# A decoder layer on one core: output projection folded into the value weights, probabilities transposed in float32

## The chip, the cores and the metric

One core of a Trainium2 chip runs the whole layer. The metric is device time in microseconds (us). The kernel before takes 1218.3 us, the median of three runs (1213.98 to 1219.08).

## The reference, cut to what matters

The layer is self-attention, cross-attention and a mixture-of-experts feed-forward net, each behind a layer norm and with a residual addition, on 2048 rows of width 256. The change touches the first of the three:

```python
x = x + attn(layernorm(x))                      # x: [1, 2048, 256]
def attn(x):
    q, k, v = split(x @ W_qkv + b_qkv, 3)       # W_qkv: [256, 768]
    scores = einsum('bqd,bkd->bqk', q, k) / 16  # one head of width 256
    p = softmax(scores)
    return (p @ v) @ W_out + b_out              # W_out: [256, 256]
```

As the rows of p sum to one, (p @ (h Wv + bv)) Wout + bout equals p @ (h (Wv Wout)) + (bv Wout + bout). Both kernels divide by the row sum after the product with the values.

## The kernel before, in words

Rows stand on the 128 partitions: 16 tiles of 128 rows, and four chunks of 512. Products that need float32 accuracy are made in bf16 from two parts, a high part (the value rounded to bf16) and a low part (what the rounding left): three passes, high by high, high by low, low by high. The order of the work is written out by hand: each engine has its own program and semaphores tie them; there is no planner.

First, SyncE issues the loads of x, of the weights (`w_qkv`, `b_qk`, two rows of `b_rows`: the four early ones, `s_w`) and of later inputs (line 1619 on).

`qkv_phase` (line 152): VectorE takes layer-norm statistics (L128, L131, L133), GpSimd the power -0.5 (L141), VectorE the normalised rows `xn` (L148). TensorE transposes a chunk of them in float32 into PSUM tile `p_t` (L259), ScalarE casts it to the high part (L235), VectorE subtracts for the low part (L197), TensorE projects: queries and keys per 128 columns into `p_qk` (L272, four outputs of six matmuls a chunk), values into `p_v` (L281). ScalarE and VectorE split these again into high (L243, L248) and low parts (L186, L192). The weights are split once (L238 ScalarE, L210 VectorE). VectorE runs all sixteen normalising instructions before its first `low` (L184). GpSimd adds the output bias to the residual x, one chunk at a time (L226), as soon as the early weights are there and the chunk is normalised.

`self_attention_phase` (line 285), for each of the 16 row tiles: four score chunks of 512 columns into `p_s` (L325), their maxima (L401, L403, L405), exponentials with row sums on ScalarE (L465) into the float32 tile `p32`; VectorE splits that in SBUF into `pp` high (L412) and low (L414), for four column groups; TensorE transposes both parts of a group in bf16 into `p_pt` (L336, eight transposes), ScalarE copies them to `ppT` (L471), TensorE multiplies with the values into `p_o` (L347, twelve matmuls a group). VectorE divides by the row sum and adds the value bias (L420); TensorE transposes that context (L363), ScalarE copies it (L476), TensorE multiplies with the output weights in float32 (L369), VectorE adds to the residual (L431). TensorE runs tile i's scores, the weighing of tile i-1, and the transposes and projection of tile i-2 interleaved; tiles 0 and 1 stand outside a hardware loop of 14 trips, in which TensorE's order is:

```python
scores(i, range(NC - 1)); transposes(i - 1, 0); scores(i, (NC - 1,))
context_T(i - 2)
for g in range(NC):                 # weigh(i - 1)
    if g + 1 < NC:
        transposes(i - 1, g + 1)
    values(i - 1, g)
project(i - 2)
```

A barrier ends each stage. Cross-attention and the experts follow and are not touched.

## Time and profile before

| what | value |
|---|---|
| median of three runs | 1218.3 us (1213.98 to 1219.08) |
| profiled execution, its own time | 1224.0 us |
| its span, first to last instruction | 1222.2 us |
| TensorE busy in the span | 1116.3 us, 91% |
| VectorE, ScalarE, GpSimd busy | 65%, 41%, 23% |
| mean granted TensorE clock | 0.955 of full speed |

Every row below is from this one profiled execution. Times are us from the span's start unless marked ns. A busy share is a mean over stages with different limits, so it is read stage by stage. PE is TensorE's matmuls (transposes too), PEld its weight loads, DVE VectorE, ACT ScalarE, POOL GpSimd. Matmuls are pipelined and their ends are modelled: the distance from one group's start to the next group's start is what they cost. The bracket behind a timeline line is the engine's idle time ahead of it and what ended it.

### The profile page before, as it was taken

What the parts mean: (1) busy time and instruction counts of PE and PEld (TensorE: products, weight loads), DVE (VectorE), ACT (ScalarE), POOL (GpSimd) and SP (SyncE); (2) the same over time, 40 slices, a digit from 0 to 9 for tenths busy, and PEclk for the clock granted to TensorE, in tenths of its full rate; (3) what the DMA queues carried; (4) which work ended last, traced back from release to release, by engine and by line L of the source; (5) the groups of instructions that cost most, each with busy time, mean ns of one, the idle gap of its engine ahead of it and who ended that gap; (6) DMA issues with size and microseconds to landing.
All of it is one profiled execution on the core that took longest, in us unless ns stands there. A gap on an engine that the chain in (4) does not pass through costs nothing. (4 is left out here: it accounts for less than half of the span.)

```text
span 1222.2 us, 23172 instructions
## 1 busy us (share of the span) xinstructions
PE 1116.3 (91%) x8541; PEld 702.2 (57%) x8542; DVE 791.0 (65%) x1570; ACT 504.4 (41%) x664; POOL 276.0 (23%) x300
## 2 busy tenths in 40 slices
PE   3889999998859999999999999988999999999992
PEld 1456776776522333333333333268988888888981
DVE  5666666665859988888888887037645444444454
ACT  2344554553311466666666666833112112211220
POOL 3200000001400325345152233524640000000046
PEclk9899999999975999999999999987999999999997
DMA  6050000000295722854391422203951111111124
GB/s 200 1 199 1 0 0 0 0 0 27 84 179 113 131 71 83 136 153 139 39 203 64 139 69 71 69 1 143 426 183 45 51 43 51 44 51 45 42 83 142
DMA packets 59087, 107.54 MB, mean 88 GB/s; under 512 B 5965, under 2 KB 47886, under 8 KB 55950
## 3 DMA queue, kind: packets, MB, share of 16 engines
q1 hardware_dynamic: 55950, 98.26, 28.4%
q0 software_dynamic: 3072, 8.39, 2.1%
q8 instruction: 43, 0.70, 0.2%
q14 instruction: 22, 0.18, 0.0%
HBM read 64.30 MB, written 42.34 MB: 87 GB/s over the span
## 5 line engine op out<-in xcount | busy, mean ns | idle before, releaser
L872 DVE TENSOR_REDUCE mx_part<-p_ring 128x1 f32<-128x512 f32 (+4 forms) x640 | 334.1, 577 | 53.8 <-PE p_ring L771 35.0
L826 ACT ACTIVATE pw<-p_st 128x1024 f32<-128x1024 f32 (+4 forms) x296 | 258.1, 918 | 170.5 <-PE p_st L742 169.6
L771 PE MATMUL p_ring<-ks,qs 96*128 96x512 bf16 (+4 forms) x640 | 202.1, 357 | 20.9 <-DMA qs<-q_parts 12.7
L771 PEld LDWEIGHTS p_ring<-ks,qs 96*128 96x128 bf16 x640 | 59.1, 98 | 188.9 <-DVE mx_part L872 139.1
L742 PE MATMUL p_st<-qs,ks 98*128 98x512 bf16 (+4 forms) x592 | 159.2, 356 | 3.7 <-DMA qs<-neg_rows 1.9
L1457 ACT ACTIVATE h<-p_h 128x1024 f32<-128x1024 f32 x52 | 53.2, 1023 | 233.9 <-PE p_h L1072 233.9
L759 PE MATMUL p_acc<-pw,vg 128*32 128x512 f32 (+4 forms) x1184 | 142.9, 555 | 3.6 <-POOL pw L840 3.1
L1072 PE MATMUL p_h<-xT,w_sb 128*128 128x256 bf16 x1104 | 126.2, 275 | 1.6 <-DVE xT L1469 0.4
L1085 PE MATMUL p_y<-w_sb,xhl 128*128 x1104 | 124.3, 273 | 0.0
L1072 PEld LDWEIGHTS p_h<-xT,w_sb 128*128 x1104 | 108.0, 99 | 17.6 <-issue 4.5
L1085 PEld LDWEIGHTS p_y<-w_sb,xhl 128*128 128x128 bf16 x1104 | 107.1, 98 | 12.0
L471 ACT COPY ppT<-p_pt 128x1024 bf16<-128x1024 bf16 x64 | 64.8, 1012 | 88.2 <-PE p_pt L336 84.1
L1477 DVE CAST xhl<-h 128x1024 bf16<-128x1024 f32 x52 | 36.5, 702 | 92.8 <-ACT h L1457 92.8
L1382 POOL DMA_INDIRECT w_sb<-y_slots,slot_idx x32 | 32.2, 1005 | 280.9 <-DMA y_slots<-ysb 271.5
L840 POOL TENSOR_SCALAR_AFFINE_SELECT pw<-pw 128x512 f32<-128x512 f32 (+1 forms) x52 | 32.9, 634 | 275.9 <-ACT pw L826 275.9
L325 PE MATMUL p_s<-qk 128*128 128x512 bf16 x384 | 89.6, 384 | 4.6 <-ACTq L458 2.7
L347 PE MATMUL p_o<-vv,ppT 128*128 128x256 bf16 x768 | 92.2, 273 | 0.0
L851 POOL TENSOR_TENSOR w_shared<-xhl,w_shared 128x512 bf16<-128x512 f32 x72 | 83.3, 1157 | 5.9
L742 PEld LDWEIGHTS p_st<-qs,ks 98*128 98x128 bf16 (+1 forms) x592 | 52.5, 99 | 53.9 <-ACT pw L826 18.1
L347 PEld LDWEIGHTS p_o<-vv,ppT 128*128 128x128 bf16 x768 | 71.9, 98 | 9.4
L141 POOL TENSOR_TENSOR rstd<-var_eps,neg_half 128x4 f32<-128x4 f32 x12 | 14.3, 1190 | 278.9 <-DVE var_eps L133 278.9
L1479 DVE TENSOR_TENSOR xhl<-h,xhl 128x1024 bf16<-128x1024 f32 x52 | 63.7, 1225 | 1.8
(159 smaller groups left out, 1338.0 us busy)
## 6 DMA issues: line engine op xcount, KB each, us to landing
w_img<-w_shared SPq DMA_DIRECT2D x16, 1024.0 KB, 5.0
w_sb<-w_img SPq DMA_DIRECT2D x8, 2048.0 KB, 25.3
xhl<-in_L_ffn_routed_up SPq DMA_DIRECT2D x8, 1024.0 KB, 8.1
xhl<-in_L_ffn_routed_down SPq DMA_DIRECT2D x8, 1024.0 KB, 7.6
xb<-x_slots SPq DMA_DIRECT2D x26, 256.0 KB, 2.7
x_slots<-zeros SPq DMA_DIRECT2D x23, 256.0 KB, 3.3
y_slots<-ysb SPq DMA_DIRECT2D x23, 256.0 KB, 2.2
ks<-k_parts SPq DMA_DIRECT2D x24, 208.0 KB, 7.7
```

Of the source, the lines that this page charges most:

```text
L325: last = pe.matmul(p_s[:, c, :], qk[a][:, k, ds(i * P, P)], qk[b][:, KC + k, c * CH:(c + 1) * CH], start=(n == 0), stop=(n == 3 * KC - 1))
L347: last = pe.matmul(p_o[:], ppT[:, g, a, b * P:(b + 1) * P], vv[w][:, kt * D:(kt + 1) * D], start=(kt == 0 and n == 0), stop=(kt == NT - 1 ...
L471: a.copy(ppT[:, g].rearrange("p r n -> p (r n)"), p_t[:, g % 2, :]).then_inc(s_pt, 1)
L742: last = pe.matmul(p_st[0:keys[j], pair, h, off:CH], ks[:, g % 2, hh * KT + j * P:hh * KT + j * P + keys[j]], qs[:, g % 2, hh * T + c * CH ...
L759: last = pe.matmul(p_acc[32 * hh:32 * hh + 32, off:CH], vg[0:keys[j], g % 2, j, hh, :], pw[0:keys[j], n % PRING, hh, off:CH], start=(j == ...
L771: last = pe.matmul(bank[:, 0:w], qs[0:STACK, g % 2, h * T + i * P:h * T + (i + 1) * P], ks[0:STACK, g % 2, h * KT + k0:h * KT + k0 + w], s ...
L826: a.activation(pw[0:keys[j], n % PRING, 2 * pair:2 * pair + 2, off:CH], p_st[0:keys[j], pair, :, off:CH], ACT.Exp, scale=1.0 / 4.0).then_i ...
L851: g.tensor_tensor(whl[:, r, 1, cols], w32[:, r, cols], whl[:, r, 0, cols], ALU.subtract).then_inc(s_wlo, 1)
L872: v.reduce_max(mx_part[:, h * TPC + i % TPC, k0 // CH:k0 // CH + 1], bank[:, 0:w], AX_X).then_inc(s_taken, 1)
L1072: last = pe.matmul(p_h[:, f * rows:(f + 1) * rows], w[:, ds(w0 + UP + (wp * KC + k) * F + f * P, P)], xT[:, (xp * KC + k) * rows:(xp * KC ...
L1085: last = pe.matmul(p_y[:, a, 0:D], hT[:, hp, f * rows + a * P:f * rows + (a + 1) * P], w[:, ds(w0 + DOWN + (wp * NF + f) * D, D)], start=( ...
L1479: v.tensor_tensor(hT[:, r, 1, half], h32[:, half], hT[:, r, 0, half], ALU.subtract).then_inc(s_hl, 1)
```

## The change: what it does

It computes Wv Wout and bv Wout + bout on the chip, in the first stage. Four float32 transposes of Wv (`value_transposes`) and six float32 matmuls (`value_out_products`, between the second and the third output of the first chunk) go to TensorE; ScalarE and VectorE split the product into the value columns of the weights. VectorE makes the new bias row in `low_wvo`, within its first `low`, and GpSimd's additions (L226 before) wait for it. The output weights become one of the four early loads, one bias row leaves, and the bias columns take in the value bias.

In self-attention the normalised context, its transposes, its copy and the output projection are gone: one instruction multiplies the weighed values by the inverse row sum and adds the residual (`add`). The probabilities are transposed in float32, four transposes a group, without a split ahead of them; ScalarE casts the high part out of PSUM (`high`), VectorE subtracts for the low part out of PSUM (`low`). The value product has two buffers. The loop is written out for all tiles.

```diff
+                def low_wvo():
+                    v.wait_ge(s_voh, 1)
+                    v.tensor_tensor(whl[:, 1, :, 2 * D:], p_v[:, 2:4, :], whl[:, 0, :, 2 * D:], ALU.subtract).then_inc(s_vol, 1)
+                    v.tensor_tensor(m.b_rows[:], p_v[:, 0, :], m.b_rows[:], ALU.add).then_inc(s_br, 1)
                 def low(c):
                     for k in range(2 * KC):
+                        if c == 0 and k == 2:
+                            low_wvo()
...
-                        v.tensor_tensor(whl[:, 1], m.w_qkv[:], whl[:, 0], ALU.subtract).then_inc(s_wl, 1)
+                        v.tensor_tensor(whl[:, 1, :, 0:2 * D], m.w_qkv[:, :, 0:2 * D], whl[:, 0, :, 0:2 * D],
+                                        ALU.subtract).then_inc(s_wl, 1)
+                        v.tensor_copy(bvb[:], m.b_qk[:, 2 * KC:3 * KC, None].to_broadcast([P, KC, P])).then_inc(s_bv, 1)
...
-                g.wait_ge(m.s_w, 16 * m.EARLY)
+                g.wait_ge(s_br, 1)
...
-                a.copy(whl[:, 0], m.w_qkv[:]).then_inc(s_wh, 1)
+                a.copy(whl[:, 0, :, 0:2 * D], m.w_qkv[:, :, 0:2 * D]).then_inc(s_wh, 1)
                 copy_xnT(0)
+                a.wait_ge(s_vt, 1)
+                a.copy(wvT[:], p_v[:, 0:2, :]).then_inc(s_vT, 1)
                 for c in range(NC):
                     for k in range(2 * KC):
+                        if c == 0 and k == 2:
+                            a.wait_ge(s_vo, 1)
+                            a.copy(whl[:, 0, :, 2 * D:], p_v[:, 2:4, :]).then_inc(s_voh, 1)
...
+                def value_transposes():
+                    pe.wait_ge(m.s_w, 16 * m.EARLY)
+                    for jb in range(KC):
+                        for ib in range(KC):
+                            last = pe.transpose(p_v[:, jb, ib * P:(ib + 1) * P],
+                                                m.w_qkv[:, ib, 2 * D + jb * P:2 * D + (jb + 1) * P], m.ident[:])
+                    last.then_inc(s_vt, 1)
+                def value_out_products():
+                    pe.wait_ge(s_vT, 1)
+                    for ib in range(KC):
+                        for jb in range(KC):
+                            pe.matmul(p_v[:, 2 + ib, :], wvT[:, jb, ib * P:(ib + 1) * P], m.w_out[:, jb, :],
+                                      start=(jb == 0), stop=(jb == KC - 1))
+                    pe.wait_ge(s_bv, 1)
+                    for jb in range(KC):
+                        last = pe.matmul(p_v[:, 0, :], bvb[:, jb, :], m.w_out[:, jb, :],
+                                         start=(jb == 0), stop=(jb == KC - 1))
+                    last.then_inc(s_vo, 1)
...
+                value_transposes()
...
+                        if c == 0 and n == 2:
+                            value_out_products()
...
+                    else:
+                        pe.wait_ge(s_vol, 1)
+                        pe.wait_ge(s_br, 1)
...
-        p_t = m.pb("p_pt", [P, 2, 2 * TPC * P], BF16, st)
-        p_o = m.pb("p_o", [P, D], F32, st)
-        p_y = m.pb("p_y", [P, 2, D], F32, st)
+        p_t = m.pb("p_pt", [P, 2, TPC * P], F32, st)
+        p_o = m.pb("p_o", [P, 2, CH], F32, st)
...
                 def transposes(i, g):
-                    pe.wait_ge(s_split, NC + i * NC + g + 1)
-                    pe.wait_ge(s_pt, i * NC + g + 1)
-                    for r in range(2):
-                        for b in range(TPC):
-                            last = pe.transpose(p_t[:, g % 2, (r * TPC + b) * P:(r * TPC + b + 1) * P],
-                                                pp[r][:, g * CH + b * P:g * CH + (b + 1) * P], m.identb[:])
+                    n = i * NC + g
+                    pe.wait_ge(s_exp, n + 1)
+                    if n >= 2:
+                        pe.wait_ge(s_pl, n - 1)
+                    for b in range(TPC):
+                        last = pe.transpose(p_t[:, g % 2, b * P:(b + 1) * P],
+                                            p32[:, g * CH + b * P:g * CH + (b + 1) * P], m.ident[:])
                     last.then_inc(s_tr, 1)
                 def values(i, g):
-                    pe.wait_ge(s_pt, 2 + i * NC + g + 1)
-                    if g == 0:
-                        pe.wait_ge(s_ctx, i + 1)
+                    pe.wait_ge(s_pl, i * NC + g + 1)
+                    if g == 0 and i >= 2:
+                        pe.wait_ge(s_nrm, i - 1)
                     for b in range(TPC):
                         kt = g * TPC + b
                         for n, (a, w) in enumerate(PASSES):
-                            last = pe.matmul(p_o[:], ppT[:, g, a, b * P:(b + 1) * P],
+                            last = pe.matmul(p_o[:, i % 2, 0:D], ppT[:, g, a, b * P:(b + 1) * P],
                                              vv[w][:, kt * D:(kt + 1) * D],
                                              start=(kt == 0 and n == 0), stop=(kt == NT - 1 and n == 2))
                     last.then_inc(s_pv, 1)
-                def weigh(i):
+                scores(0)
+                for i in range(1, NT + 1):
+                    if i < NT:
+                        scores(i, range(NC - 1))
+                    transposes(i - 1, 0)
+                    if i < NT:
+                        scores(i, (NC - 1,))
                     for g in range(NC):
                         if g + 1 < NC:
-                            transposes(i, g + 1)
-                        values(i, g)
-                def context_T(i):
-                    pe.wait_ge(s_ctx, 1 + i + 1)
-                    pe.wait_ge(s_add, i + 1)
-                    for k in range(KC):
-                        last = pe.transpose(p_y[:, 0, k * P:(k + 1) * P], ctx_n[:, k * P:(k + 1) * P], m.ident[:])
-                    last.then_inc(s_ct, 1)
-                def project(i):
-                    pe.wait_ge(s_ctT, i + 1)
-                    for k in range(KC):
-                        last = pe.matmul(p_y[:, 1, :], ctxT[:, k, :], m.w_out[:, k, :],
-                                         start=(k == 0), stop=(k == KC - 1))
-                    last.then_inc(s_y, 1)
-                scores(0)
-                scores(1, range(NC - 1))
-                transposes(0, 0)
-                scores(1, (NC - 1,))
-                weigh(0)
-                with pe.Fori(2, NT) as i:
-                    scores(i, range(NC - 1))
-                    transposes(i - 1, 0)
-                    scores(i, (NC - 1,))
-                    context_T(i - 2)
-                    weigh(i - 1)
-                    project(i - 2)
-                transposes(NT - 1, 0)
-                context_T(NT - 2)
-                weigh(NT - 1)
-                project(NT - 2)
-                context_T(NT - 1)
-                project(NT - 1)
+                            transposes(i - 1, g + 1)
+                        values(i - 1, g)
...
+                def chunk_max(i, c):
+                    v.wait_ge(s_s, i * NC + c + 1)
+                    v.reduce_max(mx4[:, c:c + 1], p_s[:, c, :], AX_X).then_inc(s_cm, 1)
+                def row_max(i):
+                    v.wait_ge(s_cm, (i + 1) * NC)
+                    v.reduce_max(mx1[:], mx4[:], AX_X).then_inc(s_m1, 1)
+                    v.wait_ge(s_m1, i + 1)
                     v.tensor_scalar(neg_max[:], mx1[:], -SCALE, None, ALU.mult).then_inc(s_max, 1)
-                def split(i):
-                    for g in range(NC):
-                        cols = slice(g * CH, (g + 1) * CH)
-                        v.wait_ge(s_exp, NC + i * NC + g + 1)
-                        v.wait_ge(s_tr, i * NC + g + 1)
-                        v.tensor_copy(pp[0][:, cols], p32[:, cols]).then_inc(s_v, 1)
-                        v.wait_ge(s_v, i * NV + NC + 2 + g)
-                        v.tensor_tensor(pp[1][:, cols], p32[:, cols], pp[0][:, cols], ALU.subtract).then_inc(s_split, 1)
-                def normalise(i):
-                    v.wait_ge(s_pv, NC + i * NC + NC)
-                    v.wait_ge(s_ct, i + 1)
-                    v.scalar_tensor_tensor(out=ctx_n[:], in0=p_o[:], scalar=rsum[:], in1=m.b_rows[:, 0:D],
-                                           op0=ALU.mult, op1=ALU.add).then_inc(s_ctx, 1)
-                def row_sums(i):
-                    v.reduce_sum(sum1[:], sums[:], AX_X).then_inc(s_v, 1)
-                    v.wait_ge(s_v, i * NV + NV)
-                    v.reciprocal(rsum[:], sum1[:]).then_inc(s_rs, 1)
+                def low(i, g):
+                    v.wait_ge(s_ph, i * NC + g + 1)
+                    v.tensor_tensor(ppT[:, g, 1, :], p_t[:, g % 2, :], ppT[:, g, 0, :], ALU.subtract).then_inc(s_pl, 1)
+                def row_sum(i):
+                    v.wait_ge(s_exp, (i + 1) * NC)
+                    v.reduce_sum(sum1[:], sums[:, i % 2, :], AX_X).then_inc(s_sum, 1)
+                    v.wait_ge(s_sum, i + 1)
+                    v.reciprocal(rsum[:, i % 2, :], sum1[:]).then_inc(s_rs, 1)
                 def add(i):
-                    v.wait_ge(s_y, 1 + i + 1)
-                    xs = m.x_res[:, ds(i * D, D)]
-                    v.tensor_tensor(xs, p_y[:, 1, :], xs, ALU.add).then_inc(s_add, 1)
-                s_rs = m.sem("row_sums", st)
-                maxima(0)
-                split(0)
-                row_sums(0)
-                maxima(1)
-                split(1)
-                v.wait_ge(s_rs, 1)
-                normalise(0)
-                v.wait_ge(s_ctx, 2)
-                row_sums(1)
-                with v.Fori(2, NT) as i:
-                    maxima(i)
-                    split(i)
-                    v.wait_ge(s_rs, i)
-                    normalise(i - 1)
-                    v.wait_ge(s_ctx, i + 1)
-                    row_sums(i)
-                    add(i - 2)
-                v.wait_ge(s_rs, NT)
-                normalise(NT - 1)
+                    xs = m.x_res[:, i * D:(i + 1) * D]
+                    v.wait_ge(s_pv, (i + 1) * NC)
+                    v.wait_ge(s_rs, i + 1)
+                    v.scalar_tensor_tensor(out=xs, in0=p_o[:, i % 2, 0:D], scalar=rsum[:, i % 2, :], in1=xs,
+                                           op0=ALU.mult, op1=ALU.add).then_inc(s_nrm, 1)
+                for i in range(NT):
+                    chunk_max(i, 0)
+                    if i >= 2:
+                        add(i - 2)
+                    chunk_max(i, 1)
+                    if i:
+                        row_sum(i - 1)
+                    chunk_max(i, 2)
+                    if i:
+                        low(i - 1, 0)
+                    chunk_max(i, 3)
+                    row_max(i)
+                    if i:
+                        for g in range(1, NC):
+                            low(i - 1, g)
                 add(NT - 2)
+                row_sum(NT - 1)
+                for g in range(NC):
+                    low(NT - 1, g)
                 add(NT - 1)
...
-                def copy_pT(i, g):
-                    a.wait_ge(s_tr, NC + i * NC + g + 1)
-                    a.wait_ge(s_pv, i * NC + g + 1)
-                    a.copy(ppT[:, g].rearrange("p r n -> p (r n)"), p_t[:, g % 2, :]).then_inc(s_pt, 1)
-                def copy_ctxT(i):
-                    a.wait_ge(s_ct, 1 + i + 1)
-                    a.wait_ge(s_y, i + 1)
-                    a.copy(ctxT[:].rearrange("p k n -> p (k n)"), p_y[:, 0, :]).then_inc(s_ctT, 1)
-                def mixed(i):
-                    copy_pT(i - 1, 1)
+                                 scale=SCALE, accum_out=sums[:, i % 2, c:c + 1]).then_inc(s_exp, 1)
+                def high(i, g):
+                    a.wait_ge(s_tr, i * NC + g + 1)
+                    if i:
+                        a.wait_ge(s_pv, (i - 1) * NC + g + 1)
+                    a.copy(ppT[:, g, 0, :], p_t[:, g % 2, :]).then_inc(s_ph, 1)
+                for c in range(NC):
+                    exps(0, c)
+                for i in range(1, NT):
+                    high(i - 1, 0)
+                    high(i - 1, 1)
                     exps(i, 0)
-                    copy_pT(i - 1, 2)
+                    high(i - 1, 2)
                     exps(i, 1)
-                    copy_pT(i - 1, 3)
+                    high(i - 1, 3)
                     exps(i, 2)
                     exps(i, 3)
-                for c in range(NC):
-                    exps(0, c)
-                copy_pT(0, 0)
-                mixed(1)
-                with a.Fori(2, NT) as i:
-                    copy_pT(i - 1, 0)
-                    copy_ctxT(i - 2)
-                    mixed(i)
-                copy_pT(NT - 1, 0)
-                copy_ctxT(NT - 2)
-                for g in range(1, NC):
-                    copy_pT(NT - 1, g)
-                copy_ctxT(NT - 1)
+                for g in range(NC):
+                    high(NT - 1, g)
...
-                    sp.dma_start(b_qk[:], b_qkv[0:2 * D].rearrange("(m p) -> p m", p=P),
+                    sp.dma_start(b_qk[:], b_qkv.rearrange("(m p) -> p m", p=P),
                                  allow_slow_non_contiguous=True).then_inc(m.s_w, 16)
-                    sp.dma_start(b_rows[:, 0:D], b_qkv[2 * D:3 * D].rearrange("(a n) -> a n", a=1).to_broadcast([P, D])
+                    sp.dma_start(w_out[:], W_out.rearrange("(k p) n -> p k n", p=P)).then_inc(m.s_w, 16)
+                    sp.dma_start(b_rows[:], b_out.rearrange("(a n) -> a n", a=1).to_broadcast([P, D])
```

## Rows read from the trace of the kernel before

**Rows 1.** Windows view: stretch, length, busy us (instructions), granted clock, DMA share, GB/s

```profile
39.10:43.60 4.50, 4.45 (x11) 1.64 (x12) 1.88 (x2) 0.69 (x1) 0.00 (x0) 0.50 0.01 4
...
103.92:117.25 13.33, 13.33 (x111) 9.67 (x110) 8.57 (x19) 7.13 (x13) 0.00 (x0) 1.00 0.01 1
```

**Rows 2.** Timeline, TensorE, one tile: start, length, engine, line, operation, count [idle before]

```profile
103.05 1.03 PE L369 MATMUL p_y<-w_out,ctxT 128*128 128x256 f32 x4
...
103.92 4.05 PE L325 MATMUL p_s<-qk 128*128 128x512 bf16 x18
...
108.25 1.46 PE L325 MATMUL p_s<-qk 128*128 128x512 bf16 x6
...
109.55 0.38 PE L363 MATMUL p_y<-ident,ctx_n 128*128 128x128 f32 x2
...
109.76 0.61 PE L336 MATMUL p_pt<-identb,pp 128*128 128x128 bf16 x8
...
110.21 1.47 PE L347 MATMUL p_o<-vv,ppT 128*128 128x256 bf16 x12
...
111.52 0.61 PE L336 MATMUL p_pt<-identb,pp 128*128 128x128 bf16 x8
```

**Rows 3.** Timeline, QKV stage, weight split and the wait at 39.15

```profile
13.73 1.47 ACT L238 CAST w_qkv_hl<-w_qkv 128x1536 bf16<-128x1536 f32 x1
...
17.36 1.75 DVE L210 TENSOR_TENSOR w_qkv_hl<-w_qkv,w_qkv_hl 128x1536 bf16<-128x1536 f32 x1
...
26.56 8.77 DVE L148 TENSOR_SCALAR xn<-x_res,mv,rstd 128x256 f32<-128x256 f32 x8
...
27.81 7.05 POOL L226 TENSOR_TENSOR x_res<-x_res,b_rows 128x1024 f32<-128x1024 f32 x3
...
35.25 2.71 DVE L186 SCALAR_TENSOR_TENSOR qk<-p_qk,b_qk,qk 128x512 bf16<-128x512 f32 x4
35.41 2.34 POOL L226 TENSOR_TENSOR x_res<-x_res,b_rows 128x1024 f32<-128x1024 f32 x1 [0.55 <-DVE xn L148]
...
39.15 7.58 PE L272 MATMUL p_qk<-xnT,w_qkv_hl 128*128 128x512 bf16 x24 [6.09 <-DVE xnT L197]
```

**Rows 4.** Tile xn, 26 to 36 us: count, duration ns min/median/max, starts

```profile
L148 DVE TENSOR_SCALAR xn<-x_res,mv,rstd x8: 400/412/2435, 26.6 to 34.9; 128x256 f32<-128x256 f32 x8
```

**Rows 5.** Timeline, QKV stage, one hand-off from float32 transposes to projections

```profile
55.24 1.04 PE L259 MATMUL p_t<-ident,xn 128*128 128x128 f32 x8
...
56.11 2.78 PE L281 MATMUL p_v<-w_qkv_hl,xnT 128*128 128x256 bf16 x24
...
56.31 1.01 ACT L235 CAST xnT<-p_t 128x1024 bf16<-128x1024 f32 x1 [0.18 <-PE p_t L259]
57.36 1.22 DVE L197 TENSOR_TENSOR xnT<-p_t,xnT 128x1024 bf16<-128x1024 f32 x1 [0.45 <-ACT xnT L235]
...
58.73 1.46 PE L272 MATMUL p_qk<-xnT,w_qkv_hl 128*128 128x512 bf16 x6
```

**Rows 6.** Lines 595 and 612: count, duration ns min/median/max, first and last start us

```profile
L595 ACT CAST parts<-p_m x16: 585/586/607, 296.3 to 351.7; 128x512 bf16<-128x512 f32 x16
...
L612 DVE TENSOR_TENSOR rest<-p_m,parts x16: 676/691/693, 296.9 to 352.5; 128x512 f32<-128x512 f32 x16
```

**Rows 7.** Timeline, VectorE and ScalarE, the same tile

```profile
109.75 0.69 DVE L401 TENSOR_REDUCE mx<-p_s 128x1 f32<-128x512 f32 x1 [1.05 <-PE p_s L325]
...
110.66 0.15 DVE L405 TENSOR_SCALAR neg_max<-mx 128x1 f32<-128x1 f32 x1
...
113.15 0.69 ACT L465 ACTIVATE p<-p_s,neg_max 128x512 f32<-128x512 f32 x1
...
114.00 1.01 ACT L471 COPY ppT<-p_pt 128x1024 bf16<-128x1024 bf16 x1
```

**Rows 8.** Timeline, the last tile of self-attention: its first transposes and last addition

```profile
277.22 0.61 PE L336 MATMUL p_pt<-identb,pp 128*128 128x128 bf16 x8
...
289.73 0.42 DVE L431 TENSOR_TENSOR x_res<-p_y,x_res 128x256 f32<-128x256 f32 x1 [2.18 <-PE p_y L369]
```

More of the change, by code:

```diff
@@ L162, in qkv_phase @@
         p_v = m.pb("p_v", [P, TPC, D], F32, st)
+        wvT = m.sb("wvT", [P, KC, D], F32, st)
+        bvb = m.sb("bvb", [P, KC, P], F32, st)
         s_bias = m.sem("bias_added", st)
+        s_bv, s_vt, s_vT = m.sem("bv_columns", st), m.sem("wv_transposed", st), m.sem("wvT_ready", st)
+        s_vo, s_voh, s_vol = m.sem("wvo_products", st), m.sem("wvo_high", st), m.sem("wvo_low", st)
+        s_br = m.sem("bias_row", st)
         s_ln, s_pow, s_xn = m.sem("ln_stats", st), m.sem("ln_pow", st), m.sem("xn_ready", st)
@@ L290, in self_attention_phase @@
         p32 = m.sb("p32", [P, T], F32, st)
-        pp = [m.sb(f"pp{r}", [P, T], BF16, st) for r in range(2)]
         ppT = m.sb("ppT", [P, NC, 2, TPC * P], BF16, st)
-        ctx_n = m.sb("ctx_n", [P, D], F32, st)
-        ctxT = m.sb("ctxT", [P, KC, P], F32, st)
         mx4 = m.sb("mx4", [P, NC], F32, st)
@@ L297, in self_attention_phase @@
         neg_max = m.sb("neg_max", [P, 1], F32, st)
-        sums = m.sb("sums", [P, NC], F32, st)
+        sums = m.sb("sums", [P, 2, NC], F32, st)
         sum1 = m.sb("sum1", [P, 1], F32, st)
-        rsum = m.sb("rsum", [P, 1], F32, st)
+        rsum = m.sb("rsum", [P, 2, 1], F32, st)
         zeros = m.sb("zeros", [P, RB // P * D], F32, st)
         p_s = m.pb("p_s", [P, NC, CH], F32, st)
-        p_t = m.pb("p_pt", [P, 2, 2 * TPC * P], BF16, st)
-        p_o = m.pb("p_o", [P, D], F32, st)
-        p_y = m.pb("p_y", [P, 2, D], F32, st)
+        p_t = m.pb("p_pt", [P, 2, TPC * P], F32, st)
+        p_o = m.pb("p_o", [P, 2, CH], F32, st)
         s_s, s_max, s_exp = m.sem("scores", st), m.sem("max_ready", st), m.sem("exp_done", st)
-        s_split, s_tr, s_pt = m.sem("split", st), m.sem("p_transposed", st), m.sem("pT_ready", st)
-        s_pv, s_ctx, s_ct = m.sem("pv_done", st), m.sem("ctx_ready", st), m.sem("ctx_transposed", st)
-        s_ctT, s_y, s_add = m.sem("ctxT_ready", st), m.sem("y_ready", st), m.sem("added", st)
-        s_v = m.sem("dve_chain", st)
-        NV = 10
+        s_tr, s_ph, s_pl = m.sem("p_transposed", st), m.sem("pT_high", st), m.sem("pT_low", st)
+        s_pv, s_sum, s_rs = m.sem("pv_done", st), m.sem("row_sum", st), m.sem("row_sum_inverse", st)
+        s_cm, s_m1, s_nrm = m.sem("chunk_maxima", st), m.sem("row_max", st), m.sem("tile_added", st)
         s_zero, s_zs = m.sem("zeroed", st), m.sem("slots_zeroed", st)
@@ L324, in scores @@
                             for k in range(KC):
-                                last = pe.matmul(p_s[:, c, :], qk[a][:, k, ds(i * P, P)],
+                                last = pe.matmul(p_s[:, c, :], qk[a][:, k, i * P:(i + 1) * P],
                                                  qk[b][:, KC + k, c * CH:(c + 1) * CH],
@@ L463, in exps @@
                         a.wait_ge(s_max, i + 1)
-                    a.wait_ge(s_split, i * NC + c + 1)
+                        if i >= 2:
+                            a.wait_ge(s_rs, i - 1)
+                    if i:
+                        a.wait_ge(s_tr, (i - 1) * NC + c + 1)
                     a.activation(p32[:, c * CH:(c + 1) * CH], p_s[:, c, :], ACT.Exp, bias=neg_max[:],
-                                 scale=SCALE, accum_out=sums[:, c:c + 1]).then_inc(s_exp, 1)
-                def copy_pT(i, g):
-                    a.wait_ge(s_tr, NC + i * NC + g + 1)
-                    a.wait_ge(s_pv, i * NC + g + 1)
-                    a.copy(ppT[:, g].rearrange("p r n -> p (r n)"), p_t[:, g % 2, :]).then_inc(s_pt, 1)
@@ L482, in mixed @@
+                for c in range(NC):
[3 more added lines that the diff above has]
+                    high(i - 1, 1)
                     exps(i, 0)
-                    copy_pT(i - 1, 2)
+                    high(i - 1, 2)
                     exps(i, 1)
-                    copy_pT(i - 1, 3)
+                    high(i - 1, 3)
                     exps(i, 2)
                     exps(i, 3)
-                for c in range(NC):
-                    exps(0, c)
@@ L1612, in build @@
         m.s_w, m.s_later = sem("qkv_weights_in"), sem("later_inputs_in")
[L1613 removed]
+        m.EARLY, m.LATER = 4, 5
         with ExitStack() as st:
```

26 lines of the change are left out of this document (5 added, 21 removed).

## The prediction

> **What bounds the kernel now.** The page's busy table comes first (its shares stand in the small table above): TensorE is busy nearly all the span, so a change pays where TensorE waits or where it has instructions less. The chain of waits covers only the last stages, which the change does not touch; so the two stages that it touches, QKV projection and self-attention, are read by stretches and then in the timeline.
>
> Between 103.92 and 117.25 us lies one self-attention tile: TensorE is busy all 13.33 us at a granted clock of 1.00 (the 2.4 GHz level), VectorE 8.57, ScalarE 7.13 [rows 1]. TensorE's stream is the period. Its starts give the parts [rows 2]: a score chunk of six matmuls 1.30 (108.25 to 109.55), eight bf16 transposes 0.45 (109.76 to 110.21), twelve value matmuls 1.31 (110.21 to 111.52), the two context transposes 0.21 (109.55 to 109.76), the four projection matmuls 0.87 (103.05 to 103.92). Four chunks, four transpose groups, four value groups and one each of the rest: 5.20 + 1.80 + 5.24 + 0.21 + 0.87 = 13.32, the period to 0.01, so loop and waits cost nothing now.
>
> In the QKV stage TensorE stands still once: 6.09 us ahead of 39.15, waiting for VectorE's low half of the second chunk's transposed rows [rows 3]. VectorE is late because of the eight normalising instructions at 26.56, which take 8.77 us. Such an instruction takes 0.40 us, three took up to 2.44 [rows 4], and beside them GpSimd runs three bias additions, 7.05 us from 27.81 [rows 3]. So GpSimd's additions hold VectorE up. After that idle time TensorE restarts at a granted clock of 0.50, the 1.2 GHz level [rows 1], and its 24 matmuls take 7.58 us [rows 3], where four chunks at 1.30 are 5.20 and some 5.36 with the last one's end.
>
> **The change in the self-attention stage.** The context transposes (0.21) and the projection (0.87) leave TensorE. The 32 bf16 transposes of a tile become 16 in float32. Eight float32 transposes of the same shape take 0.87 us, from 55.24 to the next group at 56.11 [rows 5], 0.109 each, so a group of four takes 0.44, four groups 1.74 against 1.80. The TensorE work of a tile is then 5.20 + 1.74 + 5.24 = 12.18.
>
> That row can be weighed against a rule. In the Trainium skill, page FP8 and Floating Point Precision, section TensorE Precision Notes, true FP32 is four passes through the array; with it a float32 transpose would be an estimated four times a bf16 one, and the saving would be gone (a rival below). The row bears out a factor of two.
>
> New is the hand-off of one group: transposes, ScalarE's cast of the PSUM tile (high half), VectorE's subtraction (low half), value matmuls. Before, the split stood ahead of the transposes and one ScalarE copy of 1.01 behind them. The same chain of engines stands in the QKV stage [rows 5]: the transposes' modelled end 56.28 lies 0.17 behind the next group's start, ScalarE starts 0.03 later, VectorE 0.04 behind ScalarE's end (57.32 to 57.36), TensorE 0.15 behind VectorE's (58.58 to 58.73). A 128x512 cast out of PSUM takes 0.59, a subtraction of that shape 0.69 [rows 6]. So the hand-off takes 0.17 + 0.03 + 0.59 + 0.04 + 0.69 + 0.15 = 1.67 us. What covers it on TensorE between a group's transposes and its value matmuls: for group 0 a chunk and a transpose group, 1.30 + 0.44 = 1.74; for groups 1 and 2 a value group and a transpose group, 1.75; for group 3 only the value matmuls of group 2, 1.31, as no transposes follow. So group 3 waits 1.67 - 1.31 = 0.36 us in every tile, and the others clear by 0.07 to 0.08, if neither queue is late.
>
> The queues, counted from the tile's first score matmul: three chunks end at 3.90, group 0's transposes at 4.34, the last chunk at 5.64, group 1's transposes at 6.08, then value groups and transposes in turn: group 2's end at 7.83, group 3's at 9.58, each seen 0.17 later. VectorE has finished group 0's subtraction at 5.86; the last chunk's maximum (0.69) and the row operations that end 0.37 behind it (110.44 to 110.81 [rows 7]) bring the row maximum to 6.95, then group 1's subtraction ends at 7.67 and with 0.15 stands at 7.82, against 7.83: no slack. ScalarE's first exponential starts at 6.99 and frees the queue 0.85 later (113.15 to 114.00 [rows 7]) at 7.84; group 2's transposes are seen at 8.00. The second is out at 9.5, ahead of 9.75, where group 3's are seen. VectorE sums to four maxima and four subtractions of 0.69 and some 1.2 of small ones, 6.7 of 12.5; ScalarE to four exponentials of 0.85 and four casts, 5.8. Neither becomes the bound. I take 0.36 of waiting a tile; the ends are 0 (the hand-off hidden) and 0.95 (it is 0.3 longer everywhere, below).
>
> The period is 12.54, 0.79 less. The loop made 14 trips: 11.1 us. The first tile had no projection in it and gains nothing, and pays 0.36. The tail, before 12.93 us from the last tile's first transposes at 277.22 to the end of the last addition at 290.15 [rows 8], becomes: first subtraction done at 1.96, value group at 2.11, three more value groups and two transpose groups with the wait of 0.36, 8.6, one addition of about 0.5: 9.26, or 3.7 less. Together 11.1 - 0.4 + 3.7 = 14.4 us. The loop is written out now; the instructions executed for a tile are the remaining ones, and the bound taken for fetching them is 0 to 3 us over the stage.
>
> **The change in the QKV stage.** GpSimd's additions now wait for the bias row, which VectorE makes in the middle of its first `low`, behind all normalising rows. The rows then take 8 x 0.41 = 3.3 us and end near 29.8 instead of 35.3. Then VectorE does two additions of 0.68 to 0.75, the new subtraction (0.69) and the bias row (about 0.4), so the bias row stands at 32.4; two more and the low half of the transposes (1.21) end at 35.0. TensorE's value matmuls, which now wait for the bias row, run from 32.5 to 35.15 (24 x 0.109). The second chunk's projection starts at 35.15 instead of 39.15, 4.0 us sooner, and as TensorE has no long gap ahead of it, it starts at full clock: another 7.58 - 5.36 = 2.2. Sum 6.2 us, bounds 2 (half of the start and no clock gain) and 7.
>
> GpSimd's four additions (9.4 us from 32.4) now lie beside VectorE's subtractions and additions out of PSUM. Four of these ran beside the fourth GpSimd addition at 35.25, in 2.71 us, none lengthened [rows 3]; and nobody waits for GpSimd before the stage ends some 20 us later. Of the rest of the folded work, the four transposes of Wv (0.9 at half clock) fall into TensorE's wait for the low half; the six float32 products (6 x 0.22 = 1.3) end near 28.3, ahead of VectorE's need at 31.3, and their two ScalarE copies (0.59 each) lie in its gaps. Without that cover they would cost 1.3 at most. VectorE's new broadcast copy is paid by the shorter weight split behind which it stands (1.75 for 1536 columns, now 1024, so 0.58 less) [rows 3]. The early-weight wait takes in the output weights, one bias row leaves, the bias columns grow by half: ScalarE's weight cast ends at 15.20 and is first read at 17.36, 2.2 us of slack [rows 3]. I take zero, bounds -0.5 to 1.
>
> **Sum.** 14.4 + 6.2 = 20.6 us. The profiled execution took 1224.0 (span 1222.2): 1203.4. The median shown is 1218.3, 0.5% lower, and the stages that differ are not known; the same sum off it gives 1197.7, and I say 1198. With every bound the likeliest case spans 1192 to 1204.
>
> **Rivals.** (a) The hand-off is 0.3 us longer in every group. With x for the extra, the groups wait x - 0.07, 0.06, x - 0.14 and 0.50, as each wait gives the next group cover: 2x + 0.35, or 0.95 a tile. The period is 13.13, the stage saves about 14 x 0.20 + 3.0 - 1 = 5, the whole 11: 1207. For it speaks that three of the four groups have under 0.1 us of slack; against it that each link has a row.
> (b) The same mechanism at a greater length is the slower side: place, the wait of the value matmuls on the subtraction; price, 32x over 14 trips, first tile and tail. It eats 20.6 us from x = 0.65, and is slower by 0.5% from x = 0.84, a hand-off of 2.5 us; at x = 1 the time is 1218 + 11 = 1229. A cast queued behind an exponential (0.85) would do that if it struck all four groups; only groups 2 and 3 have one ahead of them.
> (c) GpSimd's additions hold VectorE up in the new place too, and the QKV stage gains nothing: 1204. The four unlengthened additions speak against it.
> (d) Float32 transposes cost four bf16 ones, 0.225: 3.60 a tile, period 14.4, 14 x 1.07 more, tail about 1.9 less, QKV 6.2 less: 1225. The 0.87 for eight speaks against it; this is what the four passes of the page named above would make of it.
>
> **Chances.** Forecast 0.66, (a) 0.14, (c) 0.10, (b) 0.06, (d) 0.02, something that makes no difference 0.02. About 0.5% (6 us, so 1212 to 1224) is what a measurement of this kernel can tell from no change. Faster takes the forecast, (c) and most of (a): 0.87; within 0.5%: 0.06; slower: 0.07. The range is 1189 to 1209, which takes in (a) and (c) and the unknown bounds, and leaves out (b) and (d).
>
> **What would show it.** In the changed kernel: a tile period near 12.5 us with one TensorE wait of about 0.36 ahead of the last value group, released by the subtraction; float32 transpose groups 0.44 apart; the eight normalising rows in 3.3 us with GpSimd's additions behind them; no TensorE gap of several us in the QKV stage and a granted clock of 1.00 from 35 us on. The prediction is wrong if the period is above 13, if more than one value group waits, if the normalising rows or the PSUM subtractions are long, or if a later stage is longer than before by some us.

## The result, and the profile after

The changed kernel takes 1198.1 us, median of four runs (1194.3 to 1201.9), against 1218.4 us (four runs): a ratio of 0.984, with a 95% interval of 0.980 to 0.988. A second measurement, five runs beside the kernel before, gave 1195.3 against 1220.2, a ratio of 0.979 (0.977 to 0.982). The forecast was 1198, and faster.

The profiled execution took 1199.3 us, span 1197.6. These are the starts on TensorE that separate the stages, from the timelines of both kernels:

| first TensorE work of | before | after | gained by then |
|---|---|---|---|
| QKV stage | 17.50 | 17.35 | 0.2 |
| self-attention, scores | 69.36 | 63.09 | 6.3 |
| cross projection | 290.48 | 268.01 | 22.5 |
| cross-attention | 359.3 | 334.8 | 24.5 |
| end of the span | 1222.2 | 1197.6 | 24.6 |

The two stages that the change touches gave 6.1 and 16.2 us (the first counted from its own start; 0.2 us was gained ahead of it), where 6.2 and 14.4 had been forecast. Nothing is given back later.

The windows view of the kernel after answers [rows 1] (stretch, length, busy us of PE, PEld, DVE, ACT and POOL with counts, granted clock, DMA share, GB/s):

```profile
34.00:36.00 2.00, 1.95 (x16) 1.42 (x15) 1.00 (x1) 0.65 (x1) 2.00 (x1) 1.00 0.00 0
...
97.00:109.41 12.41, 12.27 (x89) 8.74 (x89) 6.43 (x13) 5.15 (x12) 0.00 (x0) 1.00 0.01 1
```

The second row is a self-attention tile, whose period is 12.43 us instead of 13.33. TensorE is not quite busy all of it any more, VectorE has fallen from 8.57 to 6.43 and ScalarE from 7.13 to 5.15. The first row is where the kernel before stood still; the granted clock is 1.00 there now.

The timeline of the kernel after around the second chunk's projection answers [rows 3]:

```profile
21.77 4.87 PE L315 MATMUL p_qk<-xnT,w_qkv_hl 128*128 128x512 bf16 x12 [1.60 <-DVE xnT L209]
...
26.41 2.83 DVE L148 TENSOR_SCALAR xn<-x_res,mv,rstd 128x256 f32<-128x256 f32 x8
26.48 1.89 PE L295 MATMUL p_v<-w_out,wvT 128*128 128x256 f32 x8
...
28.20 1.03 PE L299 MATMUL p_v<-w_out,bvb 128*128 128x256 f32 x4
29.07 2.75 PE L315 MATMUL p_qk<-xnT,w_qkv_hl 128*128 128x512 bf16 x12
...
31.07 0.42 DVE L191 TENSOR_TENSOR b_rows<-p_v,b_rows 128x256 f32<-128x256 f32 x1
...
31.57 9.27 POOL L240 TENSOR_TENSOR x_res<-x_res,b_rows 128x1024 f32<-128x1024 f32 x4 [3.75 <-DVE b_rows L191]
31.66 1.04 PE L278 MATMUL p_t<-ident,xn 128*128 128x128 f32 x8
...
32.53 2.78 PE L327 MATMUL p_v<-w_qkv_hl,xnT 128*128 128x256 bf16 x24
...
33.78 1.22 DVE L209 TENSOR_TENSOR xnT<-p_t,xnT 128x1024 bf16<-128x1024 f32 x1 [0.45 <-ACT xnT L249]
...
35.37 5.13 PE L315 MATMUL p_qk<-xnT,w_qkv_hl 128*128 128x512 bf16 x23
```

VectorE's eight normalising instructions take 2.83 us where they took 8.77, GpSimd's four additions come behind them, and the projection that started at 39.15 with the matmuls slow now starts near 35.15 (the trace lacks one of its 24 matmul records) and runs at full rate.

For the tile, a second profile of the same kernel is shown, as its trace has every score matmul. TensorE's timeline, which answers [rows 2]:

```profile
106.27 0.60 PE L378 MATMUL p_pt<-ident,p 128*128 128x128 f32 x4
106.70 3.05 PE L389 MATMUL p_o<-vv,ppT 128*128 128x256 bf16 x24
109.59 4.05 PE L366 MATMUL p_s<-qk 128*128 128x512 bf16 x18
...
122.02 4.05 PE L366 MATMUL p_s<-qk 128*128 128x512 bf16 x18
```

The period is 109.59 to 122.02, 12.43 us. The 24 value matmuls of the last two groups, from 106.70, need 2 x 1.31 = 2.62 us, and the scores start 2.89 us later: 0.27 us of waiting in them. The hand-off behind it, from the first profile, all engines (PEld is the weight load):

```profile
106.08 0.60 PE L378 MATMUL p_pt<-ident,p 128*128 128x128 f32 x4
...
106.52 3.05 PE L389 MATMUL p_o<-vv,ppT 128*128 128x256 bf16 x24
106.72 0.58 ACT L473 CAST ppT<-p_pt 128x512 bf16<-128x512 f32 x1 [0.48 <-PE p_pt L378]
...
107.34 0.69 DVE L420 TENSOR_TENSOR ppT<-p_pt,ppT 128x512 bf16<-128x512 f32 x1 [1.05 <-ACT ppT L473]
...
108.08 1.21 PEld L389 LDWEIGHTS p_o<-vv,ppT 128*128 128x128 bf16 x12 [0.37 <-DVE ppT L420]
```

The last group's transposes end at 106.68, ScalarE casts from 106.72, VectorE subtracts from 107.34 to 108.03, and TensorE's weight load goes on at 108.08 after 0.37 us of idling put down to that subtraction: 1.40 from the transposes' modelled end to the weight load, and some 1.57 from the end of their issue (106.52, where the next group starts).

And the end of the stage, which answers [rows 8]:

```profile
258.61 1.04 PE L378 MATMUL p_pt<-ident,p 128*128 128x128 f32 x8
...
267.20 0.48 DVE L433 SCALAR_TENSOR_TENSOR x_res<-p_o,rsum,x_res 128x256 f32<-128x256 f32 x1 [1.58 <-PE p_o L389]
...
268.01 1.06 PE L628 MATMUL p_t<-ident,xhl 128*128 128x128 f32 x8 [0.84 <-PEq L356]
```

From the last tile's first transposes to the end of the last addition it is 258.61 to 267.68, 9.07 us, where it was 12.93.

### The profile page after: what moved, and what is told of

Its sections match the earlier page's. It is cut to its first block and busy times, and to the rows that moved or that the text cites. A ratio compares the mean times of both kernels' runs of the same rounds, so it can differ in the third digit from the quotient of the medians.

```text
span 1197.6 us, 21630 instructions
## 1 busy us (share of the span) xinstructions
PE 1097.6 (92%) x8187; PEld 689.5 (58%) x8206; DVE 752.0 (63%) x1493; ACT 473.0 (39%) x650; POOL 275.3 (23%) x300
## 5 line engine op out<-in xcount | busy, mean ns | idle before, releaser
L366 PE MATMUL p_s<-qk 128*128 128x512 bf16 x369 | 86.5, 385 | 5.5 <-PEq L174 2.6
L473 ACT CAST ppT<-p_pt 128x512 bf16<-128x512 f32 x64 | 37.3, 585 | 110.2 <-PE p_pt L378 110.2
L410 DVE TENSOR_REDUCE mx<-p_s 128x1 f32<-128x512 f32 x64 | 44.3, 692 | 56.6 <-PE p_s L366 56.6
```

Of the source, the lines that this page charges most:

```text
L366: last = pe.matmul(p_s[:, c, :], qk[a][:, k, i * P:(i + 1) * P], qk[b][:, KC + k, c * CH:(c + 1) * CH], start=(n == 0), stop=(n == 3 * KC ...
```

## The experiments

**Where the QKV stage's gain comes from: GpSimd's additions alone.** The kernel before, with one added wait:

```diff
                 g.wait_ge(m.s_w, 16 * m.EARLY)
+                g.wait_ge(s_xn, NC * TPC)
                 for c in range(NC):
```

> The kernel before, with one edit: GpSimd's four bias additions wait until VectorE has written all sixteen normalised tiles. Theory (the additions hold VectorE up, and the gain of the QKV stage comes from moving them, not from the fold): the eight normalising instructions from 26.6 us take 2.8 us instead of 8.77, the second chunk's projection starts near 33.6 instead of 39.15 and at a granted clock of 1.00, and self-attention's first score matmul comes near 61.6 instead of 69.4, that is 7.8 us sooner, even sooner than in the changed kernel (63.1), as the folded products are not there. Self-attention keeps its period of 13.33. Rival (the additions hold VectorE up wherever they lie, or the gain comes from the fold): first score matmul at 66 or later.

Measured (timeline of this run, all engines):

```profile
25.87 2.83 DVE L148 TENSOR_SCALAR xn<-x_res,mv,rstd 128x256 f32<-128x256 f32 x8
...
28.84 9.28 POOL L227 TENSOR_TENSOR x_res<-x_res,b_rows 128x1024 f32<-128x1024 f32 x4 [1.55 <-issue]
...
32.52 5.35 PE L273 MATMUL p_qk<-xnT,w_qkv_hl 128*128 128x512 bf16 x24 [0.57 <-DVE xnT L197]
...
60.50 5.35 PE L326 MATMUL p_s<-qk 128*128 128x512 bf16 x24 [2.66 <-ACTq L459]
```

The normalising rows take 2.83 us, the second projection starts at 32.52 and the scores at 60.50, 8.9 us sooner than before (8.2 counted from the stage's first transposes, 16.8 here). One wait, with no fold at all, gives more than the whole change gives in this stage. The tile's period stays at 13.33, as expected; self-attention takes 219.5 us against 221.1, and that difference is the clock at its start (last section). The time was 1212.5 us in one run against 1220.4.

**The same, undone in the changed kernel.**

```diff
-                    v.tensor_tensor(m.b_rows[:], p_v[:, 0, :], m.b_rows[:], ALU.add).then_inc(s_br, 1)
+                    v.tensor_tensor(b_sum[:], p_v[:, 0, :], m.b_rows[:], ALU.add).then_inc(s_br, 1)
...
-                g.wait_ge(s_br, 1)
+                g.wait_ge(m.s_w, 16 * m.EARLY)
```

> The changed kernel, with GpSimd's additions put back to where they were (they wait for the early weights alone). They then add the plain output bias, so the part of the bias that comes from the value bias is left out of the result. Theory: the additions lie beside the eight normalising instructions again, which take about 8.8 us; the bias row comes near 37.9, the second chunk's projection starts near 40.6 and at a granted clock of 0.50, and the first score matmul comes near 70.8, 7.7 us later than in the changed kernel. Rival: the first score matmul within 1 us of 63.1.

Measured (timeline):

```profile
26.37 8.78 DVE L148 TENSOR_SCALAR xn<-x_res,mv,rstd 128x256 f32<-128x256 f32 x8
...
27.62 7.06 POOL L241 TENSOR_TENSOR x_res<-x_res,b_rows 128x1024 f32<-128x1024 f32 x3
...
37.55 4.14 PE L328 MATMUL p_v<-w_qkv_hl,xnT 128*128 128x256 bf16 x24 [4.56 <-DVE b_sum L192]
...
41.52 5.34 PE L316 MATMUL p_qk<-xnT,w_qkv_hl 128*128 128x512 bf16 x24
...
69.47 5.34 PE L367 MATMUL p_s<-qk 128*128 128x512 bf16 x24 [2.63 <-PEq L175]
```

The rows take 8.78 us again, the value matmuls wait 4.56 us for the bias row, and the scores start at 69.47, where the kernel before has 69.36. The gain is gone altogether; self-attention keeps its 204.9 us (69.47 to 274.38). The time was 1207.4 us in one run. The scores had been expected at 70.8, 1.3 us later than they came, and one detail missed: the slow restart falls on the value matmuls (4.14 us for 24, 2.78 at full rate), not on the projection behind them, which takes 5.34. Together the two runs say that the gain of the QKV stage is the place of GpSimd's additions, and that the folded products take some 2 us from it: from its first transposes the stage takes 43.7 us without them and 45.7 with them (44.8 to 45.6 in the other profiles of the changed kernel and of its edits in self-attention alone, where the first twelve projection matmuls differ from profile to profile).

**The wait of the last group.** The changed kernel, with that group's value matmuls behind the next tile's first score chunk:

```diff
                     if i < NT:
-                        scores(i, range(NC - 1))
+                        scores(i, (0,))
+                    if i >= 2:
+                        values(i - 2, NC - 1)
+                    if i < NT:
+                        scores(i, range(1, NC - 1))
                     transposes(i - 1, 0)
...
                             transposes(i - 1, g + 1)
-                        values(i - 1, g)
+                            values(i - 1, g)
+                values(NT - 1, NC - 1)
```

> The changed kernel, with the value matmuls of a tile's last group moved behind the first score chunk of the next tile, so that 1.30 us of other work covers the hand-off. Theory (0.25 us of the period of 12.43 is that group's wait for the subtraction, as nothing covers it): the period falls to 12.18 to 12.22, the sum of TensorE's work, no TensorE wait is put down to the subtraction in the tiles' middle, and self-attention is about 3.5 us shorter than in the changed kernel, so about 1194.5 us where that one takes 1198. Rival (the 0.25 lies in the switch between kinds of matmuls or in instruction supply): the period stays at 12.4.

> The changed kernel with the last group's value matmuls behind the next tile's first score chunk, once more, beside the changed kernel. Theory: period 12.17, self-attention 2 to 4 us shorter than the changed kernel's, the time lower by as much (a ratio to the kernel before of 0.980). Rival (given back in a later stage): no difference.

It was run twice, the second time beside the changed kernel on one chip. TensorE's timeline of the second run:

```profile
106.20 1.47 PE L389 MATMUL p_o<-vv,ppT 128*128 128x256 bf16 x12
107.51 1.46 PE L366 MATMUL p_s<-qk 128*128 128x512 bf16 x6
108.81 1.47 PE L389 MATMUL p_o<-vv,ppT 128*128 128x256 bf16 x12
110.12 2.75 PE L366 MATMUL p_s<-qk 128*128 128x512 bf16 x12
...
122.28 2.75 PE L366 MATMUL p_s<-qk 128*128 128x512 bf16 x12
```

A score chunk (107.51) now stands between the third group (106.20) and the fourth (108.81), each starts 1.30 or 1.31 after the one before, and the period is 110.12 to 122.28, 12.16 us, the sum of TensorE's work. Beside the changed kernel the two profiles have the scores at the same time (63.31 and 63.28) and the cross projection at 264.48 and 268.19: 3.7 us, which is 14 x 0.27. In time it was 1191.6 against 1195.3, ratios to the kernel before of 0.977 (0.975 to 0.980) and 0.979 (0.977 to 0.982); the first measurement gave 0.979 (0.975 to 0.982). So the wait is shown by the traces; the times lean the same way, but their intervals overlap. The median of this version is the lowest found here.

**The fold without the float32 transposes.** The changed kernel with the split of the probabilities in SBUF and bf16 transposes (the excerpt leaves out VectorE's split and ScalarE's wider copy):

```diff
-        p_t = m.pb("p_pt", [P, 2, TPC * P], F32, st)
+        p_t = m.pb("p_pt", [P, 2, 2 * TPC * P], BF16, st)
...
-                    for b in range(TPC):
-                        last = pe.transpose(p_t[:, g % 2, b * P:(b + 1) * P],
-                                            p32[:, g * CH + b * P:g * CH + (b + 1) * P], m.ident[:])
+                    for r in range(2):
+                        for b in range(TPC):
+                            last = pe.transpose(p_t[:, g % 2, (r * TPC + b) * P:(r * TPC + b + 1) * P],
+                                                pp[r][:, g * CH + b * P:g * CH + (b + 1) * P], m.identb[:])
```

> The changed kernel with its fold of the output projection and its one closing instruction, but with the probabilities split in SBUF and transposed in bf16 as before (32 transposes a tile, one 1024-wide ScalarE copy a group). Theory (the gain of self-attention is the projection that leaves TensorE, 1.08 us a tile; the float32 transposes give 0.06 and take 0.25 by the wait behind them): the period is 12.25 to 12.30, shorter than the changed kernel's 12.43, the stage 2 to 3 us shorter, the whole about 1195.5. Rival (the transposes out of PSUM are what gained): a period of 12.6 or more.

Measured (TensorE's timeline):

```profile
112.16 0.61 PE L381 MATMUL p_pt<-identb,pp 128*128 128x128 bf16 x8
...
117.86 2.78 PE L392 MATMUL p_o<-vv,ppT 128*128 128x256 bf16 x24
120.48 4.05 PE L368 MATMUL p_s<-qk 128*128 128x512 bf16 x18
124.37 0.61 PE L381 MATMUL p_pt<-identb,pp 128*128 128x128 bf16 x8
```

The period is 112.16 to 124.37, 12.21 us, with no wait between the last two groups (2.62 from 117.86 to 120.48). The stage takes 201.0 us (62.64 to 263.62) against 204.9, so the float32 transposes cost the changed kernel 3.9 us as it orders them: they save 0.06 a tile and open a wait of 0.27, which is 3.1 over 14 periods, and the rest lies in the first tile and the tail. With the last group moved, as in the experiment above, they cost nothing: that stage takes 201.2 us (63.31 to 264.48). The whole was 1193.7 us, a ratio of 0.979 (0.977 to 0.981), which overlaps with the intervals of the changed kernel and of the moved group. What gained in self-attention is the projection that left TensorE.

**How much slack the hand-off has.** The changed kernel with one, and with two, VectorE copies of 128x256 ahead of every subtraction:

```diff
                     v.wait_ge(s_ph, i * NC + g + 1)
+                    if i or g:
+                        v.wait_ge(s_pad, i * NC + g)
+                    v.tensor_copy(pad[:], m.b_rows[:]).then_inc(s_pad, 1)
```

> The changed kernel, with one VectorE copy (128x256 float32 in SBUF, 0.29 us where the changed kernel has one of that size) ahead of each subtraction, behind its wait for ScalarE's cast, so that each hand-off is 0.31 us longer. Theory (three of four groups have 0.1 to 0.2 us of slack, and VectorE's queue adds to it, as group 0's late subtraction also holds up the row maximum and group 1): group 0 waits 0.15, group 1 0.37, group 2 none, group 3 0.57, the period is 13.2 to 13.3, back at the 13.33 of the kernel before. Rival, the prediction's formula without the queue (2x + 0.35): 13.15. Rival (the hand-off is hidden on TensorE): 12.45.

> The same with two such copies, 0.6 us a group. Theory with VectorE's queue: waits of 0.44, 0.66, none and 0.86, a period near 14.1, slower than the kernel before. The prediction's formula without the queue: 13.75.

Measured with one copy (TensorE's timeline, groups 0, 1, 2 and 3 from 129.09 on):

```profile
128.61 0.60 PE L380 MATMUL p_pt<-ident,p 128*128 128x128 f32 x4
129.09 1.48 PE L391 MATMUL p_o<-vv,ppT 128*128 128x256 bf16 x12
130.41 0.60 PE L380 MATMUL p_pt<-ident,p 128*128 128x128 f32 x4
130.88 1.49 PE L391 MATMUL p_o<-vv,ppT 128*128 128x256 bf16 x12
...
132.64 1.47 PE L391 MATMUL p_o<-vv,ppT 128*128 128x256 bf16 x12
134.41 1.48 PE L391 MATMUL p_o<-vv,ppT 128*128 128x256 bf16 x12 [0.29 <-DVE ppT L425]
135.73 4.05 PE L368 MATMUL p_s<-qk 128*128 128x512 bf16 x18
```

One copy, though 0.29 us long, delays the subtraction by 0.21, since the next instruction starts before the copy's recorded end. The period is 12.73 (from 123.00 to 135.73): my expectation of 13.2 to 13.3 missed. Groups 0 and 1 start 0.48 and 0.47 after their neighbours' transposes, where 0.44 is those transposes' cost, so they wait 0.04; group 2 does not wait; group 3 starts 1.77 after group 2 instead of 1.31 and waits 0.46. With two copies (0.53 us):

```profile
130.00 0.60 PE L380 MATMUL p_pt<-ident,p 128*128 128x128 f32 x4
130.80 1.49 PE L391 MATMUL p_o<-vv,ppT 128*128 128x256 bf16 x12 [0.20 <-DVE ppT L426]
132.12 0.60 PE L380 MATMUL p_pt<-ident,p 128*128 128x128 f32 x4
132.93 1.48 PE L391 MATMUL p_o<-vv,ppT 128*128 128x256 bf16 x12 [0.20 <-DVE ppT L426]
...
134.68 1.47 PE L391 MATMUL p_o<-vv,ppT 128*128 128x256 bf16 x12
136.78 1.48 PE L391 MATMUL p_o<-vv,ppT 128*128 128x256 bf16 x12 [0.62 <-DVE ppT L426]
138.10 4.05 PE L368 MATMUL p_s<-qk 128*128 128x512 bf16 x18
```

Groups 0 and 1 wait 0.36 and 0.37, group 2 nothing, group 3 waits 0.79: 1.52 a tile, a period of 13.71 (from 124.39 to 138.10). Expected was 14.1 with VectorE's queue and 13.75 without. The queue does count in one place, as group 1 waits as long as group 0, though the prediction's formula gave it the cover of group 0's wait. The timelines of the two engines show why: ScalarE's cast for group 1 ended at 131.22, and VectorE came to its copies only at 131.65, straight behind the row maximum (131.57). In time it was 1203.5 and 1212.5 us, in one run each, against 1195.3 for the changed kernel: with two copies 17.2 us for 0.53 us, some 32 us for each us of hand-off.

## Why the prediction was right or wrong, point by point

**TensorE's stream is the tile's period, and the projection leaves it.** Borne out: 12.16 us without the wait, against 12.18 summed. The bound of 0 to 3 us for fetching the written-out loop had no row behind it; 12.16 and the wait of 0.27 fill the period, so the tiles leave no room for it.

**A float32 transpose costs two bf16 ones.** Borne out: groups of four 0.44 apart (106.27 to 106.70). Rival (d) is out.

**The hand-off, 1.67 us, and a wait of 0.36 in the last group alone.** The mechanism was right, the term too long: 0.27 was measured. ScalarE's and VectorE's parts and the steps between them came as taken; what was too large was the 0.15 taken for TensorE's resumption behind VectorE. In the runs with longer hand-offs, the matmul starts 0.06 behind the subtraction's end (134.35 to 134.41 with one copy). Fourteen periods of 0.1 us less, the tail (9.07 for 9.26) and the first tile are the 1.8 us by which the stage gained more than forecast.

**The slack of the other groups, and rivals (a) and (b).** The hand-off was not longer than taken, as (a) and (b) would have it, but shorter. The slack was underestimated by the same 0.1 us, so a hand-off longer by 0.2 costs only 0.3 a tile. The formula 2x + 0.35 gives 0.77 at x = 0.21 and 1.41 at 0.53; measured were 0.53 and 1.52. Its constant was too large, and its term of 0.06 for group 1 failed: behind VectorE's late first subtraction and the row maximum, that group waits as long as group 0. The price of 32 us for each us came out in the whole times, but by luck: from one copy to two the period grows by 0.98 us for 0.32, some three for one, as three groups wait more where the formula lets two. Self-attention takes 223.5 us with two copies (62.20 to 285.69), 18.6 over the changed kernel's 204.9, although its first 24 score matmuls ran at full clock (5.34 us) and the changed kernel's did not (7.03).

**GpSimd's additions hold VectorE up, and moving them frees it.** Shown by both runs, each way. In the Trainium skill, page SBUF — State Buffer, section SBUF: two separate sides, the port pair that VectorE and GpSimd share is held by one of them for a whole instruction, and what asks for it is a VectorE instruction in a two-port mode or with two SBUF inputs. The rows agree: the three long instructions take at most 2.44 us [rows 4] and a GpSimd addition 2.35, while VectorE's subtraction out of PSUM beside the 9.27 us of additions keeps its 1.22 at 33.78. By which of the two conditions a normalising instruction asks for the ports, no run here shows. Rival (c) is out.

**The working inside the QKV stage: 35.15.** The start came out where the sum had it, but by another path, and that is luck. The six float32 products were taken at 6 x 0.22 = 1.3 us, from the four records of the projection [rows 2]. Those four records are two matmuls: the code has KC = 2. The six products left 12 records and took 2.59 us (26.48 to 29.07), twice the term. They also lie on TensorE's path, not beside it: TensorE is busy without a gap from 21.77 to the second projection, and this stream sets the start, while the prediction had VectorE's chain as the one that is late. VectorE had time over. The normalising rows, taken at 3.3, took 2.83; the bias row stood at 31.49 instead of 32.4, a whole us ahead of the value matmuls at 32.53; and the low half began at 33.78 behind 0.45 us of waiting for ScalarE's cast of the transposes, which the products had pushed back to 31.66. It ended at 35.00, just before TensorE came free. That the fold costs this stage 2 us follows from it, and was not forecast: the rest of the folded work had been put at zero, at most 1.3.

**What the sum left out.** The profiled executions differ by 24.6 us, the two stages by 22.3. Of the rest, 1.6 is one group of four matmuls at the head of the cross projection, 3.61 us in the one profile and 1.98 in the other, both behind 1.10 us of idling: the clock (granted 0.54 over 292.6 to 296.3 before, 1.00 over 270.1 to 272.0 after), not the change, as the run that only moves GpSimd's additions has 1.98 there and the run with one copy 3.60. The base, a profiled execution 0.5% above the median, was shifted to the median. That the forecast of 1198 met the first measurement to the us is partly luck: self-attention gave 1.8 us more than forecast, the medians differ by 20.2 us in the first measurement and by 24.9 in the second, and the four runs of the changed kernel span 7.6.

## What to carry to other kernels

Find the engine whose instruction stream fills the period, add it up from start to start, and check the sum against the period: then the work taken off it is the gain, up to the first hand-off that no other work covers. A hand-off over two engines needs cover at the last step of an unrolled inner loop as well; here moving that step behind work of the next iteration brought the period down to the sum of TensorE's work. And where two things improve in one change, undo each by itself: here a single wait on GpSimd gave more than the whole change in its stage, and the float32 transposes, which looked like a small saving, cost 3.9 us until the last group was moved.

## What the runs showed of the hardware

A float32 matmul of 128x256 leaves two records of some 0.217 us each in the trace and costs 0.43 (2.59 / 6), four times a bf16 one (1.31 / 12 = 0.109); a float32 transpose of 128x128 leaves one record and costs twice a bf16 one (0.109 against 0.45 / 8 = 0.056). The four passes that the Trainium skill, page FP8 and Floating Point Precision, section TensorE Precision Notes, states for true FP32 are therefore what the products show, and not what the transposes show.

The start of self-attention shows that the granted clock can fall behind a gap, or not fall, in the same place. First the kernel before, then the kernel after (timelines), and one us of the kernel after (windows view):

```profile
69.36 5.35 PE L325 MATMUL p_s<-qk 128*128 128x512 bf16 x24 [2.66 <-ACTq L458]
```

```profile
63.09 7.03 PE L366 MATMUL p_s<-qk 128*128 128x512 bf16 x23 [2.63 <-PEq L174]
```

```profile
64.00:65.00 1.00, 1.00 (x3) 0.30 (x2) 0.00 (x0) 0.00 (x0) 0.00 (x0) 0.50 0.45 146
```

Both stood still some 2.65 us behind the same value matmuls, and both resumed at a granted clock of 1.00. In the kernel after it fell while the scores ran (0.82 over 63 to 64 us, 0.50 over 64 to 67), and the 24 score matmuls took 7.03 us instead of 5.35. In the kernel before it stayed at 1.00 there and fell during the next 18, behind a gap of 1.98 us (0.91 over 77 to 78, 0.50 over 78 to 81): 5.74 us, where the kernel after has 4.06. So the two profiles come out even. In the run that only moves GpSimd's additions neither group was slowed (5.35 and 4.06), in the first run with the last group moved both were (6.88 and 5.75): in the same place of these programs the clock cost each group 1.5 to 1.7 us or nothing.
